# Second graph layer's gate values as three rounded products, with the state split first

## The edit

The weight `gv1` joins the weights that are split, so it gets a rounded part and a rest (ScalarE rounds it, GpSimd takes the rest) in layer 0, after the last aggregate is rounded. ScalarE writes the rounded chunks 1 and 2 of the new state straight from the batch norm's scale and shift, ahead of the normalised chunks themselves; chunks 0 and 3 are rounded later as before. TensorE makes the values in a new order: for each chunk in the order 1, 2, 0, 3 all eight node tiles, with the rounded state by the rounded weight and by the weight's rest, all four slots open at once; after that, tile by tile, the rests of the state by the rounded weight. VectorE takes the rests chunk by chunk, and evacuates values slots 0 and 2 after that. Indices of the later weights move by one.

```diff
+ROUND_ORDER = (1, 2, 0, 3)
-SPLIT_WEIGHTS = ["v1", "k1", "q1", "gv0", "gq0", "gk0", "go0", "gq1", "gk1", "go1"]
+SPLIT_WEIGHTS = ["v1", "k1", "q1", "gv0", "gq0", "gk0", "go0", "gv1", "gq1", "gk1", "go1"]
...
+        ROUNDED["gv1"], REST["gv1"] = (split_at(f"GV1{c}", pt_at + 4 * FC * D * n, [P, FC, D]) for n, c in ((1, "R"), (2, "L")))
...
# GpSimd
             for l in range(L):
                 if l:
-                    rest_of_weight(7)
                     rest_of_weight(8)
+                    rest_of_weight(9)
...
-                rest_of_weight(6 + 3 * l)
+                rest_of_weight(6 + 4 * l)
...
+                if l < L - 1:
+                    rest_of_weight(7)
...
# ScalarE
                 if l:
-                    for c in range(FC):
-                        if c in (1, 2):
-                            act.wait_ge(act_chunk_ready, 3 * l - 2 + c)
-                        else:
-                            act.wait_ge(state_ready, 5 * l - (1 if c == 0 else 0))
+                    for c in (0, 3):
+                        act.wait_ge(state_ready, 5 * l - (1 if c == 0 else 0))
                         nc.scalar.activation(SXR[:, c, :], XT[:, c, :], ACT.Copy).then_inc(state_rounded, 1)
                 for j in (1, 3) if l else ():
                     copy_out(GV[:, 2 * j:2 * j + 2, :], f"gv{l}", j, lambda s: s.rearrange("p (t d) -> p t d", t=2))
                     if j == 1:
-                        round_weight(8)
+                        round_weight(9)
...
                 nc.scalar.activation(AGR[:, last, :], AG[:, last, :], ACT.Copy).then_inc(last_agg_rounded, 1)
+                if l < L - 1:
+                    round_weight(7)
...
                 take_std(4 * l + 5, 0, FC - 1)
+                if l < L - 1:
+                    act.wait_ge(bn_ready, 2 * (2 * l + 1) + 1)
+                    for c in (1, 2):
+                        nc.scalar.activation(SXR[:, c, :], XT[:, c, :], ACT.Identity, bias=bns[:, 4 + c:5 + c],
+                                             scale=bns[:, c:c + 1]).then_inc(state_rounded, 1)
                 bn_chunk(2 * l + 1, 1)
-                bn_chunk(2 * l + 1, 2)
-                take_std(4 * l + 6, FC - 1, FC)
+                if l < L - 1:
+                    take_std(4 * l + 6, FC - 1, FC)
+                    bn_chunk(2 * l + 1, 2)
...
# VectorE
                 if l:
-                    dve.wait_ge(state_rounded, FC)
-                    for j in range(4):
-                        if j % 2 == 0:
-                            copy_out(GV[:, 2 * j:2 * j + 2, :], f"gv{l}", j, two)
-                        js = slice(2 * j * P, 2 * (j + 1) * P)
-                        dve.wait_ge(psum_full, INDEX[(f"gv{l}", j)] + 1)
-                        nc.vector.tensor_tensor(XTL[:, :, js], XT[:, :, js], SXR[:, :, js].bitcast(fp32), ALU.subtract).then_inc(state_rest, 1)
+                    dve.wait_ge(act_chunk_ready, 3 * l)
+                    for i, c in enumerate(ROUND_ORDER):
+                        dve.wait_ge(state_rounded, i + 1)
+                        nc.vector.tensor_tensor(XTL[:, c, :], XT[:, c, :], SXR[:, c, :].bitcast(fp32), ALU.subtract).then_inc(state_rest, 1)
+                    for j in (0, 2):
+                        copy_out(GV[:, 2 * j:2 * j + 2, :], f"gv{l}", j, two)
...
# TensorE
-                    wait(state_rest, 2 * (n % 2 + 1))
+                    wait(state_rest, FC)
...
+            def values_from_state(l):
+
+                wr, wl = split_weight(f"gv{l}")
+                tiles = [(j, hf, slice((2 * j + hf) * P, (2 * j + hf + 1) * P)) for j in range(4) for hf in range(2)]
+                for i, c in enumerate(ROUND_ORDER):
+                    wait(state_rounded, i + 1)
+                    for j, hf, ts in tiles:
+                        dst = (begin(f"gv{l}", j) if i == 0 and hf == 0 else slot_of(f"gv{l}", j))[:, hf * D:(hf + 1) * D]
+                        mm(dst, SXR[:, c, ts], wr[:, c, :], i == 0, False)
+                        mm(dst, SXR[:, c, ts], wl[:, c, :], False, False)
+                wait(state_rest, FC)
+                for j, hf, ts in tiles:
+                    dst = slot_of(f"gv{l}", j)[:, hf * D:(hf + 1) * D]
+                    for c in range(FC):
+                        last = mm(dst, XTL[:, c, ts], wr[:, c, :], False, c == FC - 1)
+                    if hf == 1:
+                        end(last)
...
-                    pe.wait_ge(gv1_loaded, 16)
-                    token_major(f"gv{l}", gv1_whole, XT, ready=lambda k: state(2 * l, k))
+                    values_from_state(l)
```

More of the change, by code:

```diff
@@ L476, in split_source @@
                 return v1_whole
+            if name == "gv1":
+                eng.wait_ge(gv1_loaded, 16)
+                return gv1_whole
             w_ready(eng, name)
@@ L992, in _ @@
                         if n == 55:
-                            round_weight(6 + 3 * l)
+                            round_weight(6 + 4 * l)
                     elif step == "turn":
@@ L1019, in _ @@
                 if l < L - 1:
-                    round_weight(7)
+                    round_weight(8)
                 take_std(4 * l + 5, 0, FC - 1)
-                bn_chunk(2 * l + 1, 1)
-                bn_chunk(2 * l + 1, 2)
-                take_std(4 * l + 6, FC - 1, FC)
+                if l < L - 1:
[3 more added lines that the diff above has]
+                                             scale=bns[:, c:c + 1]).then_inc(state_rounded, 1)
+                bn_chunk(2 * l + 1, 1)
+                if l < L - 1:
+                    take_std(4 * l + 6, FC - 1, FC)
+                    bn_chunk(2 * l + 1, 2)
+                else:
+                    bn_chunk(2 * l + 1, 2)
+                    take_std(4 * l + 6, FC - 1, FC)
             def state_stats(n):
```

## The computation

```python
for l in range(L):                      # L = 2
    q = ((x @ Wq[l].T + bq[l]) * scaling).reshape(n, H, DH)
    k = (x @ Wk[l].T).reshape(n, H, DH)
    v = (x @ Wv[l].T).reshape(n, H, DH)
    ...                                 # softmax over the edges, agg
    attn = agg.reshape(n, D) @ Wo[l].T + bo[l]
    x = _batchnorm(x + attn, g1[l], beta1[l])
    ff = jax.nn.relu(x @ W1[l].T + b1[l]) @ W2[l].T + b2[l]
    x = _batchnorm(x + ff, g2[l], beta2[l])
return _layernorm(x, ln_g, ln_b)
```

## Where the time went without the edit

| what | us |
|---|---|
| median of 3 runs (1084.65 to 1087.87) | 1087.02 |
| the profiled execution | 1087.95 |
| its span on the core | 1086.0 |
| TensorE busy in the span | 1011.1 |
| VectorE, ScalarE, GpSimd busy | 632.7, 493.8, 246.3 |
| load of `gv1` issued at | 679.37 |
| a load of the same size, issue to landing (`W<-in_gq`) | 5.1 |

### One profiled run, no edit

The page is one execution under the profiler, slowest core; times in us unless marked ns, Lnnn a source line. Parts: engine busy times, 40 slices in busy tenths (PEclk is TensorE's granted clock), DMA queues, the critical chain, the costliest instruction groups (busy, mean ns, idle before and its releaser), DMA issues.

```text
span 1086.0 us, 15726 instructions
## 1 busy us (share of the span) xinstructions
PE 1011.1 (93%) x5787; PEld 721.4 (66%) x5794; DVE 632.7 (58%) x1087; ACT 493.8 (45%) x766; POOL 246.3 (23%) x137
## 2 busy tenths in 40 slices
PE   6999999999989999999999999989899999999925
PEld 2836556888777868777777776734777777767413
DVE  4785576468693245265656663643556566654495
ACT  1674434555524124065555663122555555651144
POOL 2000000899630513200000073011000000470400
PEclk9999999999999999999999999999999999999977
DMA  9101100002000311400001010210000001100202
GB/s 330 49 0 39 40 9 12 1 1 78 1 1 1 116 39 40 155 1 2 1 1 40 1 40 1 77 39 0 1 2 1 1 1 40 40 1 20 80 1 77
DMA packets 18528, 37.43 MB, mean 34 GB/s; under 512 B 3804, under 2 KB 5020, under 8 KB 17950
## 3 DMA queue, kind: packets, MB, share of 16 engines
q1 hardware_dynamic: 15134, 34.37, 9.2%
q10 hardware_dynamic: 3328, 2.15, 0.6%
HBM read 30.22 MB, written 4.19 MB: 32 GB/s over the span
## 4 chain that ended last, share of the span: by engine, by line
PE 75%; DVE 8%; POOL 7%; issue 6%; ACT 3%; DMA 1%; DVEq 0%; SPq 0%; ACTq 0%; POOLq 0%
PE slots L1726 62%; PE slots L1793 12%; POOL MASK L646 2%; POOL MASK L640 1%; POOL KR L645 1%; DMA W<-in_wkT 1%; POOL X L677 1%; POOL PT L637 1%; DVE XT L1464 1%; DVE PT L1522 1%; ACT X L1050 1%; DVE Q1L L1452 0%; DVE X L1610 0%; DVE XT L1485 0%; POOL WL L657 0%
## 5 line engine op out<-in xcount | busy, mean ns | idle before, releaser
L1121 DVE COPY PT<-slots 128x1024 f32<-128x1024 f32 (+1 forms) x65 | 78.9, 1214 | 71.5 <-PE slots L1793 70.4
L1726 PE MATMUL slots<-PT,XN 128*64 128x256 f32 x1024 | 117.6, 382 | 0.0
L1726 PE MATMUL slots<-KS,QS 64*128 64x512 f32 x768 | 105.6, 406 | 7.5 <-DVE KS L1512 3.1
L701 POOL TENSOR_TENSOR QS<-QF,QS 128x512 fp32r<-128x512 f32 x16 | 20.7, 1291 | 357.0 <-PE slots L1793 327.5
L745 ACT ACTIVATE PT<-slots 128x1024 f32<-128x1024 f32 x68 | 69.7, 1024 | 67.3 <-PE slots L1793 62.4
L1726 PEld LDWEIGHTS slots<-PT,XN 128*64 128x64 f32 x1024 | 70.6, 137 | 42.0 <-issue 8.9
L1522 DVE CUSTOM_DVE_ANT_0 PT<-slots,MASK 128x1024 f32<-128x1024 f32 x64 | 75.8, 1222 | 31.7 <-PE slots L1726 31.7
L1522 DVE CUSTOM_DVE_ANT_0 SM<-slots,MASK 128x1024 f32<-128x1024 f32 x64 | 75.8, 1222 | 29.8 <-PE slots L1726 29.8
L1726 PEld LDWEIGHTS slots<-KS,QS 64*128 64x128 f32 x768 | 69.7, 184 | 28.1 <-issue 6.7
L965 ACT ACTIVATE SM<-SM,nm 128x1024 f32<-128x1024 f32 x64 | 73.2, 1144 | 25.2 <-DVE nm L1522 25.2
L965 ACT ACTIVATE PT<-PT,nm 128x1024 f32<-128x1024 f32 x64 | 73.3, 1146 | 19.4 <-DVE nm L1522 19.4
(11 more groups left out here) (394 smaller groups left out, 2101.9 us busy)
## 6 DMA issues: line engine op xcount, KB each, us to landing
X<-in_x SPq DMA_DIRECT2D x4, 512.0 KB, 11.5
W<-in_wout SPq DMA_DIRECT2D x2, 1024.0 KB, 6.3
W<-in_gq SPq DMA_DIRECT2D x2, 1024.0 KB, 5.1
W<-in_gk SPq DMA_DIRECT2D x2, 1024.0 KB, 5.2
spill<-X SPq DMA_DIRECT2D x4, 512.0 KB, 2.6
SXR<-XTR SPq DMA_DIRECT2D x1, 2048.0 KB, 8.4
W<-in_w SPq DMA_DIRECT2D x2, 1024.0 KB, 4.9
W<-in_go SPq DMA_DIRECT2D x2, 1024.0 KB, 5.3
```

The lines of the kernel that those rows point to most:

```text
L701: nc.gpsimd.tensor_tensor(QS[:, j % 2, 1, :], QF[:], QS[:, j % 2, 0, :].bitcast(fp32), ALU.subtract).then_inc(q_split, 1)
L1121: nc.vector.tensor_copy(dst, src).then_inc(dve_evacuated, 1)
L1726: return nc.tensor.matmul(o_, lhsT, rhs, start=start, stop=stop)
```

## Forecast, written ahead of the run

The prediction took TensorE's unbroken chain from the values to the first keys as the bound: 5.3 us saved on products less 0.4 us later start is 4.9, so 1087.0 gives 1082.1 us, with 1079.3 to 1085.2 us for 8 times in 10.

## Timing with the edit

New time over old: 0.9959, so close to no change.

| kernel | median, us | range, runs |
|---|---|---|
| before | 1087.02 | 1084.65 to 1088.26, 7 |
| changed | 1082.04 | 1080.42 to 1084.55, 7 |

The ratio is 0.9959 with a 95% interval of 0.9944 to 0.9975: about 4.5 us less, between 2.7 and 6.1. The medians differ by 4.98 us.

What follows compares the result with a forecast made beforehand.

Steps and rivals of the forecast that it cites:

- TensorE sets the end here, so the products count in full: From the values through the first queries and keys, TensorE's chain is unbroken for 38.62 us, so product cost goes straight into time.
- Each rounded product costs 0.228 us, 96 cost 21.9: In the values, 96 rounded products at 0.228 us each, read from the queries behind, take 21.9 us.
- The full products cost 27.15 us: In the values, removing 32 full-precision products takes away 27.15 us, from 729.31 to 756.46 us; net saving 5.3 us.
- The start comes 0.4 us later: The first values product waits for ScalarE's rounded chunk 1 instead of VectorE's chunk 0, giving back about 0.4 us.
- Nothing else stops TensorE: Rounded chunks, VectorE's rests (near 739, needed near 744) and weight splits all arrive in time; key weights' split with 1.5 us spare.
- the feared late split of the key weights: Behind the values, split 5 us late and TensorE's full clock lost: near 1089 us; slower by over 0.3% given 0.05.
- The saving moves to the end: Stages behind follow one another and move with the 4.9 us saved, from 1087.0 to 1082.1 us.

## Review

### Why the prediction was right

The main cause of the measured outcome is that the values' products cost TensorE less time in a place where TensorE alone sets the time: 21.88 us for 96 rounded products instead of 27.15 us for 32 full ones, on an unbroken chain, with the first of them only 0.4 us later than before. With the full products put back into the changed kernel, in their old order and with VectorE's old order, and all else of the change kept, the kernel took 1088.5 us, 0.18% more than before; the changed kernel takes 1082.0, 0.41% less.

That 1082.0 us came so near the forecast 1082.1 is in part luck: single runs of the changed kernel lie between 1080.4 and 1084.6 us, and the saving is known only as 2.7 to 6.1 us. The forecast's mechanism is borne out by the stage, where 5.3 us were saved.

Point by point:

- *TensorE sets the end here, so the products count in full.* Right. With a third of the new products left out (those with the weight's rest) the stage lost 5.6 us more, and the kernel took 1078.0 us.
- *Each rounded product costs 0.228 us, 96 cost 21.9.* Right, 21.88 us. It was read from the distance of starts in the queries behind, the same shape. The records' own durations of 0.39 us would have made the change look like a loss: 96 times 0.39 is 37 us.
- *The full products cost 27.15 us.* A little too small. The second query product came 0.63 us behind the first where others come 0.228 behind, so 0.4 us of the last full product's time hid behind the first query's start; in the changed kernel the step from first query product to key block is 11.08 us, 0.42 less than before. With that, the stage gained 5.3 us where 4.9 were forecast.
- *The start comes 0.4 us later, as the first product waits for ScalarE's rounded chunk.* Right: it starts 1.34 us behind the batch norm's scales instead of 0.96.
- *Nothing else stops TensorE.* Right in each part: the state's rests ready at 738.0 (forecast 739), needed at 743.8; value weight rounded at 683.87 to 685.79 and its rest taken at 685.87 to 690.50, in time that ScalarE and GpSimd had idle; rest of the key weights ready at 755.2 (forecast 755.6), 1.35 us ahead of the first key product, so the feared late split of the key weights did not come.
- *The saving moves to the end.* Right: behind the second key block the changed kernel's profile needs 317.8 us and that of before 318.0.

What the forecast did not see is how much hangs on the order in which the state is rounded. It priced the start by its delay alone. With the state rounded as late as before, and the cheaper products kept, the kernel took 1087.1 us, no faster than before (ratio 1.0003): the start came 3.7 us later, and the granted clock of TensorE, which had fallen during the 5.8 us wait, cost another 2.3 us. With 20 useless products put into that wait the clock stayed at 1.00, and those 2.3 us of the stage were gone, though the whole kernel, at 1085.9 us, was not shorter beyond the scatter. With the products of the state's rests made at once instead of last, TensorE waited 4.8 us for VectorE, the clock fell in the same way, and the kernel took 1088.4 us. So the cheaper products are the cause of the gain, and the early rounding and the late rests are its conditions: each alone, when undone, cost all of it.

For TensorE's two rates the Trainium skill, page "TensorE: Matmul & The Clock Gate", section "Wait — 56ns, not 53.3ns?", states a distance of starts of 426.7 ns for 512 columns at the low clock and 215.7 ns at full clock. The traces here agree with the first (0.427 us) and show more than the second: 0.228 us, for products that each have their own load of stationary data.

On the cost of a full product the Trainium skill, page "FP8 and Floating Point Precision", section "TensorE Precision Notes", states that true FP32 takes four passes through the array. The trace comes near it in the time: 27.15 us over 32 full products is 0.85 us each, 3.7 times the 0.228 us of a rounded one; three rounded products of 0.228 us are 0.68 us.

### What to carry to other kernels

Where TensorE runs without a break, price a product by the distance of starts in the same shape, and three rounded products replace a full one at 0.68 us for 0.85; the gain is there only if all their inputs arrive as early as the full ones' did. Put the operand that is ready first in the first pass, straight from the scales, and the operand that comes last (the rests) in a pass behind. When an input comes late, add to the delay the slow products that may follow it: here a wait of 5.8 us cost 2.3 us beyond itself.

### What the runs showed of the hardware

The granted clock of TensorE went with its waits in this stage: in the profiles with a wait of 1.76 and 2.14 us it stayed at 1.00; with one of 5.84 us (state rounded late), and with one of 4.77 us that followed one of 2.14 us and two products (rests' products at once), it was down to 0.51 and 0.50 in the first microseconds behind, where the products came 0.427 us apart. With the long wait filled it stayed at 1.00.

The clock can also differ between profiles with equal waits. At the start of layer 0's output projection, TensorE had waited 0.86 us both before and after the change, but before, the granted clock was low at first and eight matmuls came 0.43 us apart, and after, it was full. Windows of 660 to 712 us, with the granted clock as the third figure from the end, of the kernel before:

```profile
660.00:712.00 52.00, 50.31 (x237) 33.84 (x233) 23.08 (x41) 11.09 (x16) 1.23 (x1) 0.97 0.12 41
```

and of the changed kernel:

```profile
660.00:712.00 52.00, 50.16 (x245) 33.46 (x241) 23.25 (x42) 14.17 (x19) 6.92 (x2) 1.00 0.13 41
```

The stretch from the projection's start to the hidden layer took 33.70 us before and 32.14 after. Of the experiments' profiles, three show the low clock there and two do not, with no edit that touches that place. At layer 1's output projection, behind a wait of 0.80 us in both, it was 0.57 in the first 4 us with the weight's rest left out, and 1.00 in the changed kernel. A difference of 1.6 us between two profiles can come from this alone. What decides it in a given execution stays open.
